# A transformer layer's last batch: a place table of its own for its two halves

**Trace summary.** One profiled execution on the slowest core, in us unless ns is written; L12 is line 12 of the kernel. 1 busy time (PEld: TensorE's weight loads), 2 busy tenths in 40 slices (PEclk: granted clock), 3 DMA queues, 4 the chain that ended last, 5 costly groups with the idle time before them and its releaser, 6 DMA issues.

```text
span 496.2 us, 6852 instructions
## 1 busy us (share of the span) xinstructions
PE 339.7 (68%) x2307; PEld 172.1 (35%) x2338; DVE 268.0 (54%) x650; ACT 198.6 (40%) x387; POOL 233.5 (47%) x316
## 2 busy tenths in 40 slices
PE   2257678377766788676787977777767567456685
PEld 1113243123324323343353333334522334332363
DVE  4255648256637754577567637675741356521464
ACT  2103455145551576344344754452368222125210
POOL 7544776677762755464156556632666311001100
PEclk9756989799978999789898997999999759859589
DMA  1595106405052403100524013005000001320000
GB/s 50 132 148 135 65 22 133 88 1 96 23 122 86 86 2 70 26 25 1 128 87 99 2 47 51 3 0 127 23 7 0 3 0 38 76 37 4 0 3 19
DMA packets 19845, 25.62 MB, mean 52 GB/s; under 512 B 2327, under 2 KB 18107, under 8 KB 18515
## 3 DMA queue, kind: packets, MB, share of 16 engines
q1 hardware_dynamic: 19019, 24.50, 22.4%
q10 hardware_dynamic: 792, 0.69, 0.5%
HBM read 18.65 MB, written 6.01 MB: 50 GB/s over the span
## 4 chain that ended last, share of the span: by engine, by line
PE 36%; DVE 21%; DMA 8%; issue 8%; ACT 7%; POOL 5%; SPq 1%; ACTq 0%; POOLq 0%; DVEq 0%
PE bank L393 32%; DVE mx L1330 6%; DMA Qx<-qx_scr 4%; DVE mxx L1444 4%; ACT Px L1172 2%; DMA Ks<-k_scr 2%; PE bank L482 2%; DMA qx_scr<-qx_part 1%; POOL Ps L958 1%; DVE Ps L1338 1%; POOL rstdx L934 1%; ACT xe L1139 1%; DVE ga L1525 1%; ACT th L1197 1%; PE bank L402 1%
## 5 line engine op out<-in xcount | busy, mean ns | idle before, releaser
L958 POOL TENSOR_TENSOR Ps<-Ps,dec 128x512 f32<-128x512 f32 x128 | 161.3, 1278 | 92.0 <-ACT Ps L1107 91.9
L1330 DVE TENSOR_REDUCE mx<-bank 128x1 f32<-128x384 f32 (+3 forms) x176 | 107.4, 636 | 81.5 <-PE bank L393 80.8
L1107 ACT ACTIVATE Ps<-bank 128x512 f32<-128x512 f32 x128 | 74.6, 594 | 93.8 <-PE bank L393 74.6
L393 PE MATMUL bank<-Ks,Qs 125*128 125x128 bf16 (+3 forms) x256 | 68.0, 328 | 8.0 <-DMA Ks<-k_scr 7.5
L393 PE MATMUL bank<-Qs,Ks 128*128 128x384 bf16 (+3 forms) x240 | 55.2, 307 | 20.2 <-DVE Ps L1338 18.3
L393 PE MATMUL bank<-diag_b,id_b 128*128 128x128 bf16 (+2 forms) x168 | 43.2, 257 | 33.7 <-DVE mx L1330 13.7
L393 PE MATMUL bank<-xeT,wgu_sb 128*128 128x512 f32 (+1 forms) x100 | 47.4, 593 | 9.7 <-DVE hm L1537 3.6
L393 PE MATMUL bank<-Ps,Vs 128*32 128x256 f32 (+3 forms) x512 | 48.0, 471 | 0.0
L393 PEld LDWEIGHTS bank<-diag_b,id_b 128*128 128x128 bf16 x176 | 17.6, 100 | 77.8 <-DVE mx L1330 36.8
L1172 ACT ACTIVATE Px<-bank 77x512 f32<-77x512 f32 x64 | 35.4, 589 | 22.0 <-PE bank L393 19.9
L1338 DVE TENSOR_TENSOR Ps<-bank,dec 128x512 f32<-128x512 f32 x32 | 22.0, 686 | 34.1 <-ACT bank L1111 33.3
(11 more groups left out here) (153 smaller groups left out, 438.4 us busy)
## 6 DMA issues: line engine op xcount, KB each, us to landing
Qs<-q_scr SPq DMA_DIRECT2D x21, 192.0 KB
Qx<-qx_scr SPq DMA_DIRECT2D x9, 384.0 KB
Ks<-k_scr SPq DMA_DIRECT2D x14, 128.0 KB
Ks<-k_scr SPq DMA_DIRECT2D x7, 192.0 KB
q_scr<-q_part SPq DMA_DIRECT2D x3, 384.0 KB, 2.5
k_scr<-k_part SPq DMA_DIRECT2D x3, 384.0 KB, 2.5
qx_scr<-qx_part SPq DMA_DIRECT2D x3, 384.0 KB, 2.5
Qx<-qx_scr SPq DMA_DIRECT2D x6, 192.0 KB
```

Source lines behind the costliest of these rows:

```text
L393: return pe.matmul(dst, lhsT, rhs, start=start, stop=stop, skip_group_check=True)
L958: pool.tensor_tensor(Ps[:, t % TPG, :], Ps[:, t % TPG, :], dec[:, kind_of(t), :], ALU.mult).then_inc(dec_pool, 1)
L1107: act.activation(Ps[:, t % TPG, :], sc.bank((b, t))[:, :], ACT.Exp, scale=SCALE)\
L1330: dve.tensor_reduce(mx[:, qt, g:g + k], m.bank(key)[:, 0:k * w_].rearrange("p (h k) -> p h k", k=w_), axis=AX_X, op=ALU.max, negate=True). ...
```

**Old kernel.**

- time, median of 3 runs: 495.88 us (493.72 to 497.27)
- the profiled execution: 497.95 us, span 496.2 us
- TensorE matmul busy: 339.7 us, 68%
- VectorE busy: 268.0 us, 54%
- ScalarE busy: 198.6 us, 40%
- GpSimd busy: 233.5 us, 47%
- mean granted TensorE clock: 0.876

**Computes.**

```python
x = x + attn(layernorm(x))          # softmax(q k / sqrt(8) + causal decay) v, then Wo
x = x + xattn(layernorm(x), ctx)    # softmax(q k / sqrt(8) - 10000 (1 - mask)) v
x = x + ffn(layernorm(x))
# ffn: combine = normalised top 2 of sigmoid(x @ gate.T), times 2.5
#      out = sum_e combine[e] * (silu(x @ wg[e].T) * (x @ wu[e].T)) @ wd[e].T
#            + the same with the shared weights, unweighted
```

**Change tried.** The two halves of the last batch get tables of their own (`*_TAIL`, and `TAIL_MAX` and `TAIL_SCORES` in place of every second entry of the common lists). The second half is 4 steps (one slot) behind the first in place of two slots. In the new tables gate and up of all five chunks stand ahead of the first weighting, and the weightings and down-projections follow. Batch 2's places stay, and two of the common places move by a step (in `X_SCORES`, and `mask`); `SP_AT`'s store moves by a slot.

```diff
-LAG = 2
+LAG = 4
+LAG_BEFORE = 0
...
-X_SCORES = [(8, 1), (8, 1), (8, 2), (8, 2), (8, 3), (8, 3), (9, 0), (9, 0), (9, 1), (9, 2), (9, 2), (10, 0), (10,
+X_SCORES = [(8, 1), (8, 1), (8, 2), (8, 3), (8, 3), (9, 0), (9, 0), (9, 1), (9, 1), (9, 2), (9, 2), (10, 0), (10,
...
+TAIL_MAX = [(5, 2), (5, 3), (6, 0), (6, 1), (6, 1), (6, 2)]
+TAIL_SCORES = [(8, 0), (8, 2), (8, 2), (8, 3), (9, 0), (9, 1), (10, 0), (10, 2)]
+PE_TAIL = dict(last=(0, 1), heads=(0, 3), at=(1, 2), out=(2, 0), c_norm=(3, 1), c_queries=(3, 3), c_turn=(7, 0),
+               c_values=[(9, 0), (9, 2), (10, 0), (11, 0)], c_tail=[(11, 1), (11, 2)], e_in=(12, 3), logits=(13, 3),
+               e_turn=(15, 0), wt=[(16, 3), (17, 1), (17, 2), (18, 0)],
+               expert=[(13, 3), (14, 2), (15, 0), (15, 2), (16, 0)], y=[(17, 3), (18, 0), (18, 2), (18, 2), (19, 0)])
+ACT_TAIL = dict(last=(0, 2), at=(1, 2), c_norm=(3, 0), c_front=(3, 1), c_queries=(3, 3), c_turn=(7, 0),
+                c_out=[(9, 3), (11, 0)], e_norm=(12, 2), e_in=(13, 0), logits=(13, 2), e_turn=(15, 0),
+                expert=[(14, 0), (14, 3), (15, 1), (15, 3), (16, 1)])
+DVE_TAIL = dict(heads=(1, 1), result=(2, 1), c_project=(4, 0), c_tail=[(11, 3), (12, 0)], routing=(13, 1),
+                combine=(13, 3), expert=[(14, 0), (14, 3), (15, 1), (15, 3), (16, 1)],
+                wt=[(17, 0), (17, 1), (17, 2), (18, 0)], y=(19, 0))
+POOL_TAIL = dict(c_norm=(2, 1), c_split=(6, 3), e_norm=(12, 2), e_split=(13, 2))
+SP_TAIL = dict(queries=(3, 1), c_rows=(6, 3), store=(18, 2))
...
-    for i in range(2 * SLOTS):
-        slot(i, us=[(i, (TAIL, 0)), (i - LAG, (TAIL, 1)), (i + SLOTS, (TAIL - 1, 0))])
+    for i in range(3 * SLOTS):
+        slot(i, us=[(0, 0, (TAIL, 0)), (LAG, 0, (TAIL, 1)),
+                    (LAG_BEFORE - STEPS * SLOTS, STEPS * SLOTS, (TAIL - 1, 0))])
+
+
+def places(i, j, us):
+    for start, first, u in us:
+        step = STEPS * i + j - start
+        if step >= first:
+            yield divmod(step, STEPS), u
...
-                    for iu, u in us:
-                        at_ = (iu, j)
+                    for now, u in places(i, j, us):
+                        table = PE_TAIL if in_two(u) else PE_AT
```

More of the change, by code:

```diff
@@ L72 @@
               logits=(13, 1), e_turn=(14, 2), expert=[(14, 2), (15, 1), (15, 3), (16, 1), (16, 3)])
-DVE_AT = dict(tail=(8, 0), stats=(2, 2), project=(5, 3), mask=(2, 0), context=(4, 3), heads=(1, 1), result=(2, 1),
+DVE_AT = dict(tail=(8, 0), stats=(2, 2), project=(5, 3), mask=(2, 1), context=(4, 3), heads=(1, 1), result=(2, 1),
               c_project=(4, 1), c_tail=[(12, 0), (12, 1)], routing=(13, 2), combine=(14, 0),
@@ L79 @@
 SP_AT = dict(load=(2, 0), late=(0, 0), queries=(3, 2), parts=(6, 0), early=(6, 1), keys=(5, 3), c_rows=(7, 0),
-             rows={0: (11, 0), 1: (1, 3), 2: (4, 3), 3: (7, 3)}, store=(16, 1))
+             rows={0: (11, 0), 1: (1, 3), 2: (4, 3), 3: (7, 3)}, store=(17, 1))
+TAIL_MAX = [(5, 2), (5, 3), (6, 0), (6, 1), (6, 1), (6, 2)]
[12 more added lines that the diff above has]
+SP_TAIL = dict(queries=(3, 1), c_rows=(6, 3), store=(18, 2))
 DECAY_AT = {3: (1, 0), 7: (1, 3)}
@@ L148, in x_max_at @@
 def x_max_at(u):
-    return X_MAX[0::2] if in_two(u) else X_MAX
+    return TAIL_MAX if in_two(u) else X_MAX
 def x_scores_at(u):
-    return X_SCORES[0::2] if in_two(u) else X_SCORES
+    return TAIL_SCORES if in_two(u) else X_SCORES
 def x_halves(u):
@@ L162, in run_slots @@
         for i in range(SLOTS):
-            slot(i, s=s, us=[(i + SLOTS * n, (s - 1 - n, 0)) for n in range(min(s, 2))])
-    for i in range(2 * SLOTS):
-        slot(i, us=[(i, (TAIL, 0)), (i - LAG, (TAIL, 1)), (i + SLOTS, (TAIL - 1, 0))])
+            slot(i, s=s, us=[(-STEPS * SLOTS * n, 0, (s - 1 - n, 0)) for n in range(min(s, 2))])
+    for i in range(3 * SLOTS):
[6 more added lines that the diff above has]
+            yield divmod(step, STEPS), u
 class Ring:
@@ L697, in slot @@
                                 context_values()
-                    for iu, u in us:
-                        at_ = (iu, j)
+                    for now, u in places(i, j, us):
+                        table = PE_TAIL if in_two(u) else PE_AT
                         for n, place in enumerate(x_max_at(u)):
-                            if at_ == place:
+                            if now == place:
                                 c_max(u, n)
-                        for v, place in enumerate(PE_AT["c_values"]):
-                            if at_ == place:
+                        for v, place in enumerate(table["c_values"]):
+                            if now == place:
@@ L705, in slot @@
                                 c_values(u, v)
                         for t, place in enumerate(x_scores_at(u)):
-                            if at_ == place:
+                            if now == place:
                                 c_score(u, t)
-                        if at_ == PE_AT["last"] and not u[1]:
+                        if now == table["last"] and not u[1]:
                             s_values(u[0], SLOTS - 1)
-                        if at_ == PE_AT["heads"]:
+                        if now == table["heads"]:
@@ L712, in slot @@
                             s_heads(u)
-                        if at_ == PE_AT["at"]:
+                        if now == table["at"]:
                             s_at(u)
-                        if at_ == PE_AT["out"]:
+                        if now == table["out"]:
                             s_out_proj(u)
-                        if at_ == PE_AT["c_norm"]:
+                        if now == table["c_norm"]:
                             c_norm(u)
-                        if at_ == PE_AT["c_queries"]:
+                        if now == table["c_queries"]:
@@ L720, in slot @@
                             c_queries(u)
-                        if at_ == PE_AT["c_turn"]:
+                        if now == table["c_turn"]:
                             c_max_turn(u)
                         for half in x_halves(u):
-                            if at_ == PE_AT["c_tail"][half]:
+                            if now == table["c_tail"][half]:
                                 c_tail(u, half)
-                        if at_ == PE_AT["e_in"]:
+                        if now == table["e_in"]:
@@ L727, in slot @@
                             experts_in(u)
-                        if at_ == PE_AT["logits"]:
+                        if now == table["logits"]:
                             logits(u)
-                        if at_ == PE_AT["e_turn"]:
+                        if now == table["e_turn"]:
                             weights(u)
                         for c in range(FC - 1):
-                            if at_ == PE_AT["wt"][c]:
+                            if now == table["wt"][c]:
                                 expert_weight(u, c)
@@ L735, in slot @@
                         for c in range(FC):
-                            if at_ == PE_AT["expert"][c]:
+                            if now == table["expert"][c]:
                                 expert(u, c)
                         for c in range(FC):
-                            if at_ == PE_AT["y"][c]:
+                            if now == table["y"][c]:
                                 expert_out(u, c)
@@ L874, in slot @@
                             stacks_in(s, 1)
-                    for iu, u in us:
-                        if (iu, j) == SP_AT["queries"]:
+                    for now, u in places(i, j, us):
+                        table = SP_TAIL if in_two(u) else SP_AT
+                        if now == table["queries"]:
                             x_queries(u)
@@ L885, in slot @@
                             x_keys()
-                    for iu, u in us:
-                        if (iu, j) == SP_AT["c_rows"]:
+                    for now, u in places(i, j, us):
+                        table = SP_TAIL if in_two(u) else SP_AT
+                        if now == table["c_rows"]:
                             c_max_rows(u)
-                    for iu, u in us:
-                        if (iu, j) == SP_AT["store"]:
+                    for now, u in places(i, j, us):
+                        table = SP_TAIL if in_two(u) else SP_AT
+                        if now == table["store"]:
                             store_y(u)
@@ L1012, in slot @@
                             clear_scratch()
-                    for iu, u in us:
-                        if (iu, j) == POOL_AT["c_norm"]:
+                    for now, u in places(i, j, us):
+                        table = POOL_TAIL if in_two(u) else POOL_AT
+                        if now == table["c_norm"]:
                             x_norm_step(u, 0)
-                        if (iu, j) == POOL_AT["c_split"]:
+                        if now == table["c_split"]:
                             c_max_split(u)
-                        if (iu, j) == POOL_AT["e_norm"]:
+                        if now == table["e_norm"]:
```

(59 more changed lines are left out.)

**Forecast.** The prediction took no busy engine but one chain after the last batch's self-attention as the bound. Query load 8 us plus feed-forward part 4 us made 12 of 495.9 us: 484 us predicted, from 475 to 493.

**Effect.** The edit saved 3.4% of the run time.

The changed kernel takes 479.21 us (median of 4 runs) against 495.06 us of the kernel before on the same chip: ratio 0.9655, 95% interval 0.9587 to 0.9723. The profiled execution has a span of 476.6 us against 496.2 us.

What follows compares the result with a forecast made beforehand.

Steps and rivals of the forecast that it cites:

- the second half's query load would land 8 us sooner: Cross-attention query load through DRAM, last batch: the second half's lands near 430.8 instead of 438.8, 8 us off the path.
- the second load follow straight on the first: Query loads of both halves: the second's starts at the first's end, 425.48, and takes its own 5.29 us.
- the second half being one slot behind: Last batch's cross-attention: at this lag the second half's query projection stands ahead of the first half's maxima, giving the 8 us.
- the feed-forward part it said 4 us: Behind the second half's normalisation: last four chunks lose about 6 of 12 us, weightings and down-projections give back about 2.
- the reason given: Feed-forward chunks: each gate and up waits for tanh and two VectorE steps; all five in front, two banks in flight.
- 8 and 4 us: The two terms, query load and feed-forward part of the last batch, summed to 12 us of 495.9.
- The way in which it could end slower: Last batch: about 3 us delay, both loads slowed to some 10 us, weightings queueing 4 us; about 502 us.

**Why the prediction was right, and where it was not.**

The main cause of the measured outcome, a ratio of 0.9655 (479.2 us), is that two things were changed together. The second half's query round trip through DRAM starts ahead of the first half's maxima, which brings the second half's softmax denominators 10.4 us sooner; and gates and ups stand ahead of the routing weights and of the weightings, without which, in the trace, the chain behind the denominators is 9.1 us longer (the ratio with the feed-forward places alone put back was 0.9774). The numbers that show it: with the lag of one slot alone the ratio was 1.002, with the new tables alone 0.9863, with both 0.9655, and with the lag and the new feed-forward places, but the old ones up to cross-attention, 0.9671; counted in the traces, the stretch from batch 2's last normalisation step to the last sum is 101.5 us before, 100.2 with the lag alone, 97.8 with the tables alone and 85.2 with both.

Point by point:

- The prediction said that the second half's query load would land 8 us sooner, since VectorE's split would no longer stand behind the first half's maxima. The landing is right: 7.8 us, counted from batch 2's last normalisation step. With that split alone put back behind five of the six maxima the load landed 6.4 us later and the ratio was 0.9787. That the 8 us were met so closely is partly luck. It had the second load follow straight on the first, 5.3 us behind it; the loads were issued 7.7 us apart, so the halves coming closer gave 5.7 us (13.4 us apart before). The other 2 us came from a gain that it did not count: the new places brought the first half's own load forward, from 26.5 to 24.6 us behind that step.
- It gave this to the second half being one slot behind. That step failed. With the lag alone, in the old places, the split did run ahead of the maxima, but the load landed only 2.9 us sooner: the query projection then stood behind batch 2's chunks on TensorE and the query write behind batch 2's store on SyncE. It takes the lag and the new places up to the query write; with the old places up to cross-attention put back the load landed at 42.5 us, with the new ones at 39.1.
- It did not count that the second half, once close to the first, also passes its scores faster. Landing to denominators took 21.5 us in place of 24.2, 2.6 us of the gain; one likely reason, which no run took alone, is that the last exponential no longer stood behind the first half's normalisation on ScalarE.
- For the feed-forward part it said 4 us, from chunks that follow each other sooner with two banks in flight and with the weightings behind. The term measured 5.9 us. With the two slots of lag kept, the new tables took 3.9 us off this part (26.5 for 30.4), the size that it said. At one slot the reason given is the smaller one in the traces: with weightings and down-projections left behind all gates, and only the routing weights put back in front of the first gate, the chain took 32.5 us in place of 24.5. What counts there is that TensorE has gates to compute while VectorE and GpSimd work out the routing weights. The times of that kernel (ratio 0.9687, 0.9597 to 0.9777) neither show these 8 us nor rule out a good part of them.
- It added 8 and 4 us as if they were independent. The feed-forward order does pay alone (0.9863, with the two slots of lag kept), but the lag does not: at one slot the old feed-forward order makes the chain behind the denominators 33.6 us, longer than the 30.4 us of the kernel before, where the first half was 10 us ahead and its gates filled the wait. The sum came out near the measured one, 12 us against 15.9, because both parts were in the change; for either part alone the working would have failed.
- The way in which it could end slower (both loads slow each other, batch 2 delays the first half) did not come about: the second half's load was issued 7.7 us behind the first half's and took 5.19 us from its last issue, no more than the 5.29 us before, and the first half's was issued 1.9 us sooner than before. Whether two loads in flight slow each other stays untested: the first had ended before the second was issued (no DMA traffic from 419.0 to 419.5 us).

The granted clock of TensorE differs as well in the stretch of the 9 us. In both kernels it falls about where TensorE waits for the first half's normalisation (1.98 us with the lag alone, 1.97 us in the changed kernel). With the lag alone TensorE then waits for the routing weights too (2.05 us), and in the windows from 460 to 480 us the clock is 0.50, the lower of the two levels (1.2 GHz); a chunk's gate and up takes 2.02 to 2.07 us at 467.08 and 470.28. In the changed kernel the gates come ahead of the routing weights: the first three take 2.05, 1.61 and 1.11 us, the clock is 0.66 from 450 to 460 and 1.00 from 460 to 470, and the next four chunks take 3.72 us, 0.93 each. (The kernel before also had 0.50 from 460 to 470 us.) The Trainium skill, page "TensorE: Matmul & The Clock Gate", section "What's actually happening", says that "the default state is throttled, and activity releases the throttle"; these rows agree.

Left open: how much of the 8 us that the routing weights cost in one trace more executions would bear out, and how the 8 us divide into the later start (8.1 in place of 4.0 us behind the denominators, so 4.1 us) and the rest, the lower clock among it; no run took the clock alone. And the gain of the new places up to cross-attention, 3.5 us in the trace when they are put back, is below what the times could show (ratio 0.9671 against 0.9655, intervals of 1.4%).

**What to carry to other kernels.**

When two pieces of the same work are staggered, the stagger can hide waits inside each of them; before closing it up, look for what the leading piece did during the other's waits, and put independent work there first. A round trip through memory starts only when every stage ahead of it is through, on each engine and at the issuing of DMAs too: here the projection behind another batch's chunks on TensorE and the write behind its store on SyncE kept a lag of one slot from giving more than 2.9 of 7.8 us. Where a change has two parts, price them together as well as one by one: here the single effects, 0.2% slower and 1.4% faster, add up to 1.2%, and both together gave 3.4%.

**What the runs showed of the hardware.**

Four matmuls of the same form (128 x 256) took 2.02 us at a granted clock of 0.50 (467.08, window 460 to 470) and 1.03 us at 0.99 (481.39, window 480 to 490), both in the kernel with the lag alone. So where TensorE waits ahead of a burst, the wait's length need not be the whole cost: with the routing weights put back in front of the gates the first gate came 4.1 us later, the gates ran in windows with a granted clock of 0.67 and 0.82 (460 to 480), those of the changed kernel in windows with 0.66 and 1.00 (450 to 470), and in that trace the chain from the denominators to the last sum became 8.0 us longer. How much of the difference is the clock, no run shows.

A write of the query parts took 2.04 us where it was issued alone in the changed kernel, and 2.59 us in the kernel with the lag alone, where batch 2's store had been issued 0.4 us ahead of it on the same queue. In that trace the store, which looks like an end of batch 2's own, went with 1.15 us of waiting and 0.55 us more of transfer for the next stage's write. With the store put back to its old place in the changed kernel, where the write is issued ahead of it, the write took 2.03 us and the load came no later (38.3 us behind the common step).
